# Line convolutions of a four-direction sweep: shared products of even and odd positions, one chain of four images

### Which function is being tuned?

```python
# x: (8, 64, 128, 128). A first block x = x + L0(gn(x)) is computed before; the part below is the second.
def _slice_conv(s, K, pad):                      # 9 taps along the line, 64 -> 64 channels
    kern = jnp.transpose(K[:, 0], (0, 2, 1))
    y = lax.conv_general_dilated(jnp.swapaxes(s, 1, 2), kern, (1,), [(pad, pad)])
    return jnp.swapaxes(y, 1, 2)

def step(prev, xi):                              # one line from the line before it
    new = xi + jax.nn.relu(_slice_conv(prev, K, pad))
    return (new, new)

y = jnp.transpose(x, (0, 2, 3, 1))
y = _sweep(y, kernel_td, PAD_W, False)           # 127 steps down the rows
y = _sweep(y, kernel_dt, PAD_W, True)            # 127 steps up
y = jnp.swapaxes(y, 1, 2)
y = _sweep(y, kernel_lr, PAD_H, False)           # 127 steps over the columns
y = _sweep(y, kernel_rl, PAD_H, True)            # and back
...
x = x + _L1_conv_ref(_gn(x), ...)                # the residual is x before the normalisation
```

### Which lines change?

A step of four images is now one chain. Positions of the packed line are taken in twins: with x the packed line of 64 columns and T0 to T4 the five matrices, the even output is (T0+T1) x[-1] + (T2+T3) x[+1] + T0 (x[-2]-x[-1]) + T2 (x[0]-x[+1]) + T4 x[+2], and the odd output is the same first two products plus T1 (x[0]-x[-1]) + T3 (x[+2]-x[+1]) + T4 x[+3]. `joint` holds T0+T1 and T2+T3 of each sweep and an identity. The two shared products go to the bank of the even outputs, ScalarE copies them to `shared`, and a matmul with the identity adds them to the bank of the odd outputs: 9 matmuls of 128 columns (4 images x 32 twins) per step. VectorE makes the odd positions of the new line, the differences `down` and `up`, and the even positions; ScalarE copies the last difference column (`edge`) and copies each line to `y` (`keep`, `turn`), and in TD it normalises the next rows between steps. In RL VectorE adds the residual to each column as soon as it is final (`final`). The residual comes in eight parts of 16 columns through three buffers, which hold the loaded rows in TD. `x1_rows` has another order of dimensions, with the images inside groups of eight positions. The output is stored in two parts, columns 64 to 127 of every row during RL and columns 0 to 63 after it, the latter from two DMA queues (SyncE's and ScalarE's); the rows of the second half are loaded during the end of RL.

```diff
-CHAINS = 2
-CB = HB // CHAINS
-N = CB * W2
+OCTS = 8
+OW = W2 // OCTS
+TWINS = W2 // 2
+N = HB * TWINS
...
-    x1s = nc.dram_tensor("x1_rows", (2, C, H, HALVES, PAIRS, W2), F32, kind="Internal").ap()
+    x1s = nc.dram_tensor("x1_rows", (2, C, H, HALVES, OCTS, PAIRS, OW), F32, kind="Internal").ap()
...
+            tap = taps[:, :, :].rearrange("p (s d) m -> p s d m", d=SHIFTS)
+            both = joint[:, 0:SWEEPS * 2, :].rearrange("p (s n) m -> p s n m", n=2)
+            for n in range(2):
+                nc.gpsimd.tensor_tensor(both[:, :, n, :], tap[:, :, 2 * n, :], tap[:, :, 2 * n + 1, :], ALU.add)
+            nc.gpsimd.tensor_copy(joint[:, SWEEPS * 2, :], matrix(M_ID)).then_inc(joint_ready, 1)
...
-        line = sb("line", [P, CHAINS, CB, W2 + 2 * MARGIN])
-        fresh = sb("fresh", [P, CHAINS, 2, CB, W2])
-        res = sb("res", [P, OUTS, 2, OUTBLOCKS, HB, SIDEW])
-
-        line_zero = sem("line_zero")
-        rows_in = [sem(f"rows_in{r}") for r in range(INFLIGHT)]
+        line = sb("line", [P, 2, HB, W2 + 2 * MARGIN])
+        down = sb("down", [P, HB, TWINS + 1])
+        up = sb("up", [P, HB, TWINS + 1])
+        down_base = sb("down_base", [P, HB, TWINS])
+        up_base = sb("up_base", [P, HB, TWINS])
+        shared = sb("shared", [P, HB, TWINS])
+        res = sb("res", [P, RESBUFS, 2, H2, HB, OW])
...
+            def share(q, number):
+                act.wait_ge(shared_done, number)
+                nc.scalar.activation(shared[:, :, :], sums(q), ACT.Copy).then_inc(shared_ready, 1)
+
+            def edge(q, number):
+                act.wait_ge(odd_ready, number)
+                nc.scalar.activation(down[:, :, TWINS:TWINS + 1], line[:, q, :, MARGIN + W2 - 1:MARGIN + W2],
+                                     ACT.Copy, scale=-1.0).then_inc(edge_ready, 1)
+
+            def keep(q, dst, src, number):
+                act.wait_ge(even_ready, number)
+                nc.scalar.activation(dst, src, ACT.Copy).then_inc(kept, 1)
+
+            def turn(q, i, hp, number):
+                act.wait_ge(even_ready, number)
+                blk = y[hp * C:(hp + 1) * C, bass.ds((i + 1) * BLOCK, BLOCK)]\
+                    .rearrange("p (b j a) -> p a b j", b=HB, a=2)
+                for dx in range(2):
+                    last = nc.scalar.activation(blk[:, dx], line[dx * C:(dx + 1) * C, q, :, MARGIN:MARGIN + W2],
+                                                ACT.Copy)
...
+            def store_low(s):
+                act.wait_ge(final_ready, (s + 1) * W)
+                for m in range(OUTS):
                     for p in range(PAIRS):
...
+                        act.dma_start(dst[1, :, rows, 0:SIDEW], src[:, p, rows, 0:SIDEW])\
+                            .then_inc(lower_out_act[m], 16)
...
+                edge(0, state(s, TD, 0))
+                for n in range(STEPS):
+                    share(side_of(TD, n % 2), steps(s, TD, n))
+                    if n >= 1:
+                        q = side_of(TD, (n - 1) % 2)
+                        keep(q, row(n).rearrange("p (b j) -> p b j", b=HB), inner(q), state(s, TD, n))
+                    k = n // LOADROWS + 1
+                    if n % 2 == 0 and k < LOADS:
+                        normalise(s, k, n % LOADROWS // 2)
+                    edge(side_of(TD, n % 2), state(s, TD, n + 1))
...
-            def step(sweep, c, parity, number):
-                pe.wait_ge(line_ready[c], number)
-                for d in range(SHIFTS):
-                    last = nc.tensor.matmul(sums(c, sweep, parity), taps[:, sweep * SHIFTS + d, :],
-                                            line[:, c, :, d:d + W2], start=(d == 0), stop=(d == SHIFTS - 1))
-                last.then_inc(sum_ready[c], 1)
+            def step(s, sweep, half, n):
+                q = side_of(sweep, half)
+                even, odd = sums(q), sums(2 + q)
+                before = 1 - q
+                tap = [taps[:, sweep * SHIFTS + d, :] for d in range(SHIFTS)]
+                now, sumno = state(s, sweep, n), steps(s, sweep, n)
+                pe.wait_ge(odd_ready, now)
+                nc.tensor.matmul(even, joint[:, 2 * sweep, :], every_other(before, -1), start=True, stop=False)
+                nc.tensor.matmul(even, joint[:, 2 * sweep + 1, :], every_other(before, 1),
+                                 start=False, stop=True).then_inc(shared_done, 1)
+                nc.tensor.matmul(odd, tap[4], line[:, before, :, MARGIN + 3:MARGIN + W2 + 2:2], start=True, stop=False)
+                pe.wait_ge(down_ready, now)
+                nc.tensor.matmul(odd, tap[1], down[:, :, 0:TWINS], start=False, stop=False)
+                pe.wait_ge(edge_ready, now)
+                nc.tensor.matmul(odd, tap[3], down[:, :, 1:TWINS + 1], start=False, stop=False)
+                pe.wait_ge(shared_ready, sumno)
+                nc.tensor.matmul(odd, joint[:, SWEEPS * 2, :], shared[:, :, :], start=False, stop=True)\
+                    .then_inc(odd_done, 1)
+                pe.wait_ge(up_ready, now)
+                nc.tensor.matmul(even, tap[0], up[:, :, 0:TWINS], start=False, stop=False, skip_group_check=True)
+                nc.tensor.matmul(even, tap[2], up[:, :, 1:TWINS + 1], start=False, stop=False, skip_group_check=True)
+                pe.wait_ge(even_ready, now)
+                nc.tensor.matmul(even, tap[4], line[:, before, :, MARGIN + 2:MARGIN + W2 + 1:2],
+                                 start=False, stop=True, skip_group_check=True).then_inc(even_done, 1)
...
-            def step(sweep, c, parity, src, dst, number):
-
-                dve.wait_ge(sum_ready[c], number)
-                nc.vector.scalar_tensor_tensor(out=inner(line, c), in0=sums(c, sweep, parity), scalar=0.0, in1=src,
-                                               op0=ALU.max, op1=ALU.add).then_inc(line_ready[c], 1)
-                nc.vector.scalar_tensor_tensor(out=dst, in0=sums(c, sweep, parity), scalar=0.0, in1=src,
-                                               op0=ALU.max, op1=ALU.add).then_inc(y_ready[c], 1)
+            nc.vector.memset(line[:, :, :, :], 0.0)
+            nc.vector.memset(up[:, :, 0:1], 0.0).then_inc(zero_done, 1)
+            dve.wait_ge(zero_done, 1)
+
+            def step(s, sweep, half, n, x, free=None):
+                q = side_of(sweep, half)
+                even, odd = sums(q), sums(2 + q)
+                xo, xe = x
+                after, sumno = state(s, sweep, n + 1), steps(s, sweep, n)
+                if free is not None:
+                    dve.wait_ge(kept, free)
+                dve.wait_ge(odd_done, sumno)
+                nc.vector.scalar_tensor_tensor(out=every_other(q, 1), in0=odd, scalar=0.0, in1=xo,
+                                               op0=ALU.max, op1=ALU.add).then_inc(odd_ready, 1)
+                dve.wait_ge(odd_ready, after)
+                nc.vector.tensor_tensor(down_base[:, :, :], every_other(q, -1), xe, ALU.subtract)
+                nc.vector.tensor_tensor(up_base[:, :, :], every_other(q, 1), xe, ALU.subtract)\
+                    .then_inc(base_ready, 1)
+                dve.wait_ge(even_done, sumno)
+                dve.wait_ge(base_ready, sumno)
+                nc.vector.scalar_tensor_tensor(out=down[:, :, 0:TWINS], in0=even, scalar=0.0,
+                                               in1=down_base[:, :, :], op0=ALU.max, op1=ALU.subtract)\
+                    .then_inc(down_ready, 1)
+                nc.vector.scalar_tensor_tensor(out=up[:, :, 1:TWINS + 1], in0=even, scalar=0.0,
+                                               in1=up_base[:, :, :], op0=ALU.max, op1=ALU.subtract)\
+                    .then_inc(up_ready, 1)
+                nc.vector.scalar_tensor_tensor(out=every_other(q, 0), in0=even, scalar=0.0, in1=xe,
+                                               op0=ALU.max, op1=ALU.add).then_inc(even_ready, 1)
...
+                def final(w, q, k, dx, j, number):
+                    dve.wait_ge(even_ready, number)
+                    r = res[:, (s * OCTS + k) % RESBUFS, dx, :, :, bass.ds(j, 1)].rearrange("p i b j -> p b (i j)")
+                    nc.vector.tensor_tensor(whole_col(w), inner(q), r, ALU.add).then_inc(final_ready, 1)
+
+                for k in range(OCTS):
+                    n = s * OCTS + k
+                    dve.wait_ge(res_in[n % RESBUFS], 16 * 4 * (n // RESBUFS + 1))
+                    if k == 0:
+                        final(W - 1, side_of(LR, 0), k, 1, OW - 1, state(s, RL, 0))
+                        step(s, RL, 0, 0, col_parts(W - 2))
+                        final(W - 2, side_of(RL, 0), k, 0, OW - 1, state(s, RL, 1))
+                    skip = 1 if k == 0 else 0
+                    with dve.Fori(0, OW - skip) as it:
+                        for half in range(2):
+                            m = it * 2 + (2 * OW * k - 1 + 2 * skip + half)
+                            w = it * -2 + (W - 1 - 2 * OW * k - 2 * skip - half)
+                            step(s, RL, 1 - half, m, col_parts(w))
```

(195 more changed lines are left out.)

170 lines of the change are left out of this document (71 added, 99 removed).

### What did one profiled run look like?

How to read it: one execution, slowest core, us unless ns; L and a number is a source line. 1 busy time by engine, 2 the same in 40 slices (tenths; PEclk the granted TensorE clock), 3 DMA queues, 4 the chain that set the end, 5 groups by cost and what they waited for, 6 DMA issues and landing times. The chain is left out here.

```text
span 3134.3 us, 59488 instructions
## 1 busy us (share of the span) xinstructions
PE 2775.7 (89%) x21646; PEld 2512.2 (80%) x21646; DVE 1821.1 (58%) x4907; ACT 673.3 (21%) x1513; POOL 445.2 (14%) x283
## 2 busy tenths in 40 slices
PE   5989966536999999999999996999999999999980
PEld 2435622216999999999999996999999999999980
DVE  6677399994444444466666663444444566666661
ACT  0166432226000555400000002200555300000000
POOL 0054177770000000000000403000000000000410
PEclk9999986867999999999999998999999999999995
DMA  6400057779600000000000418850000000000518
GB/s 269 173 17 1 28 160 210 209 207 266 96 3 0 0 0 0 0 0 0 0 0 0 76 31 241 215 80 0 0 0 0 0 0 0 0 0 0 86 35 200
DMA packets 445717, 204.17 MB, mean 65 GB/s; under 512 B 274928, under 2 KB 439024, under 8 KB 439408
## 3 DMA queue, kind: packets, MB, share of 16 engines
q1 hardware_dynamic: 445680, 203.75, 24.7%
HBM read 136.59 MB, written 67.11 MB: 65 GB/s over the span
## 5 line engine op out<-in xcount | busy, mean ns | idle before, releaser
L1056 PE MATMUL bank<-line,taps 128*128 128x128 f32 x20320 | 2274.8, 274 | 44.0 <-DVE line L1091 42.3
L1056 PEld LDWEIGHTS bank<-line,taps 128*128 128x128 f32 x20320 | 2273.9, 191 | 44.8 <-DVE line L1091 42.7
L1079 DVE SCALAR_TENSOR_TENSOR line<-bank,y 128x128 f32<-128x128 f32 x2032 | 675.4, 332 | 1059.5 <-PE bank L1056 1055.0
L1081 DVE SCALAR_TENSOR_TENSOR y<-bank,y 128x128 f32 (+1 forms) x1520 | 565.2, 372 | 0.0
L1036 ACT ACTIVATE y<-fresh 64x128 f32 (+1 forms) x1024 | 326.6, 319 | 655.1 <-DVE fresh L1081 649.1
L940 POOL TENSOR_TENSOR y<-y,res 128x1024 f32<-128x1024 f32 x50 | 124.5, 2523 | 2227.2 <-DVE y L1081 2122.4
L755 PE MATMUL bank<-z,c 128*128 128x512 f32 x256 | 174.7, 848 | 115.2 <-ACT g L783 111.8
L755 PEld LDWEIGHTS bank<-z,c 128*128 128x128 f32 x256 | 67.6, 276 | 221.5 <-ACT g L783 151.5
L1025 ACT ACTIVATE y<-y,gn_bias,gn_scale x128 | 93.7, 802 | 675.7 <-DMA y<-x_rows 674.5
L1081 DVE SCALAR_TENSOR_TENSOR fresh<-bank,y 128x128 f32<-128x128 f32 x512 | 143.2, 280 | 0.0
L855 DVE SCALAR_TENSOR_TENSOR x<-fly,xc 128x512 f32<-128x512 f32 x96 | 128.9, 1393 | 12.5 <-POOL fly L800 12.5
(11 more groups left out here) (143 smaller groups left out, 841.4 us busy)
## 6 DMA issues: line engine op xcount, KB each, us to landing
xb<-in_x SPq DMA_DIRECT2D x16, 2048.0 KB, 16.9
xc<-in_x SPq DMA_DIRECT2D x32, 1024.0 KB, 5.9
x_rows<-x SPq DMA_DIRECT2D x64, 512.0 KB, 7.6
y<-x_rows SPq DMA_DIRECT2D x32, 1024.0 KB, 8.4
res<-x_rows SPq DMA_DIRECT2D x512, 64.0 KB, 2.7
out<-y SPq DMA_DIRECT2D x128, 256.0 KB, 4.8
taps<-in_kern SPq DMA_DIRECT2D x1, 1280.0 KB, 5.3
mat<-in_mats SPq DMA_DIRECT2D x1, 384.0 KB, 7.6
```

Of the source, the lines that this page charges most:

```text
L1056: last = nc.tensor.matmul(sums(c, sweep, parity), taps[:, sweep * SHIFTS + d, :], line[:, c, :, d:d + W2], start=(d == 0), stop=(d == SHIF ...
L1079: nc.vector.scalar_tensor_tensor(out=inner(line, c), in0=sums(c, sweep, parity), scalar=0.0, in1=src, op0=ALU.max, op1=ALU.add).then_inc(l ...
L1081: nc.vector.scalar_tensor_tensor(out=dst, in0=sums(c, sweep, parity), scalar=0.0, in1=src, op0=ALU.max, op1=ALU.add).then_inc(y_ready[c], 1)
```

### What were the times without the change?

| what | us |
|---|---|
| time, median of 3 | 3136.21 |
| the profiled execution: its own time | 3136.05 |
| its span | 3134.3 |
| PE busy | 2775.7 (89%) |
| VectorE busy | 1821.1 (58%) |
| ScalarE busy | 673.3 (21%) |
| matmuls of the sweeps (L1056), instructions | 20320 |
| TensorE idle between the two halves, one wait (PE line L1056 for DVE line L1091) | 28.9 |
| start of the last residual sums (DVE L940) | 3044.01 |

### What was predicted before the run?

Expected the loop from `down_ready` through VectorE to bind, not TensorE's nine matmuls: rows -41, LR +41, RL +76, tail -40, pause -17, head +5 us, sum +24, 3160 us; 8 in 10 between 3040 and 3260.

### What happened to the run time?

The kernel now needs 13.4% more time.

The changed kernel takes 3555.29 us (median of 4 runs, 3551.9 to 3555.71) against 3135.68 us before: a ratio of 1.1336, 95% interval 1.1316 to 1.1355. It is slower by 420 us, and outside the range that was forecast.

A forecast was written before the change was run, and what follows sets the result against it.

The forecast's parts named there:

- nine matmuls: Sweep steps on TensorE: nine matmuls would take 2.01 us against 2.23 for ten, but only if one chain keeps TensorE full.
- the ring: Loop from `down_ready` through matmuls, odd result, differences and `down`: 2.15 us in rows (-41 us), 2.39 in LR (+41 us).
- outside the steps: Three terms beside the sweep steps: tail about -40 us, pause between the halves -17 us, head +5 us.
- The strongest way to the other side: VectorE's differences and self-waits cheaper, TensorE full in rows at 2.01 us, columns near 2.25: about 2977 us; faster 0.37.
- The residual in RL: VectorE's residual add in RL, some 0.6 us, starts the next odd result about 0.14 late: 2.53 us a step, +76 us.
- ScalarE's copy of the shared products: ScalarE's share copy in each step just fits, with about 0.2 us to spare.
- The end after the last step: Tail after the sweeps: only half of the output is left for the 94 us stretch, about -40 us.
- The pause between the halves: The 29 us between the two halves shrink to about 12, -17 us.
- The head: Before the sweeps: larger groups of stores cost +5 us.
- the 226 us: Saving over 1016 steps from nine matmuls at 2.01 us a step, only if one chain keeps TensorE full.

### Why was the prediction wrong?

**The main cause of the outcome.** The change puts four images into one chain in which VectorE's odd result, two differences and `down` stand in a row between TensorE's matmuls, with no second chain to fill the time. A step takes 2.51 us (DT) to 2.78 us (RL) where the kernel before took 2.23. Over 1016 steps that is 424 us. With the two differences taken out of that chain and the amount of work kept (they were made from the line before, and so were not the ones that the convolution needs), the kernel took 3156.85 us instead of 3555.29.

**The mechanism was forecast rightly.** The prediction said that nine matmuls (2.01 us) would not set the step, that a ring from `down` over three matmuls, the odd result and two differences to `down` would, and that TensorE would wait. The chain of waits shows this ring, piece for piece.

**The step that failed is the size of the ring.** It was put at 2.15 us in rows and 2.39 in LR; measured were 2.50 (one step of DT, chain of waits) and 2.74. Piece by piece in rows:

| piece of the ring | forecast | measured |
|---|---|---|
| three matmuls behind the wait for `down` | 0.83 | 0.95 |
| to the start of the odd result | 0.11 | 0.18 |
| odd result | 0.29 | 0.30 |
| VectorE waits for its own odd result | 0.05 | 0.13 |
| two differences | 0.48 | 0.50 |
| VectorE waits for its own differences | 0.05 | 0.09 |
| `down` | 0.29 | 0.30 |
| back to TensorE | 0.05 | 0.04 |

The operations themselves were right to 0.01 or 0.02 us. The time between them was taken too small: 0.26 us forecast for the four hand-overs, 0.44 measured, and the first matmul behind a wait was taken to run like one in a stream. The 0.05 us for VectorE's wait on itself came from no row. That wait, 0.13 us as measured, holds a register operation of the loop (0.05 us in the chain of waits) and the time around it: with all loops written out and constants in their place, this wait took 0.02 us and the kernel 3363.3 us, 192 less (the register operations of TensorE and ScalarE went with them). A pair of matmul instructions takes 0.22 us in a stream; behind a wait the next one started 0.33 us after it.

The sum turned on this: an error of 0.35 us in a ring is 356 us over 1016 steps. With 0.35 us more per step the forecast of 3160 us would have been 3516; the rest lies outside the steps, where the forecast was 48 us too low (the terms of the steps are rounded, so this adds up to within 10 us). The strongest way to the other side that was named, waits cheaper than estimated and TensorE full, was the opposite of what happened: the waits were dearer. (Its sum has a slip: 0.02 us over all 508 column steps is 10 us and not 5.)

**TD had a term that the prediction put at nothing.** It took DT and TD as alike. ScalarE normalises the next rows during TD, and in thirty steps of the two halves VectorE waits for it: they take 3.20 to 3.22 us and their neighbours 2.47 to 2.54, about 21 us in all. In the kernel before no step of TD but the first is longer than 2.4 us. This is read from the trace; no run moved that work.

**The residual in RL** was to cost 0.14 us a step more than LR. It cost 0.04: the operation took 0.62 us as estimated, but the ring around it was longer and hid it. It came to the surface when the ring was shortened: with the second difference moved behind `down`, RL rose to 2.89 us while LR fell to 2.50.

**ScalarE's copy of the shared products** was called just fitting. In DT it ended 0.52 us before the matmul that reads it (1301.32 + 0.28, matmul at 1302.12), so it was no limit there.

**Outside the steps** the forecast was -52 us and the trace shows -4. The end after the last step was right: half of the output was left for it, and it went from 91.0 to 44.8 us, -46 against -40. The other two terms were not. The pause between the halves was to shrink by 17 us and grew by 16. The trace shows why: ScalarE issues 32 stores itself, and only then normalises the first rows of the second half. Its timeline between the halves:

```profile
2121.56 38.28 ACTq L1091 DMA_DIRECT2D out<-y  x32
2160.03 2.93 ACT L1056 ACTIVATE y<-res,gn_bias,gn_scale 128x512 f32<-128x512 f32 x4 [40.69 <-issue]
```

One issue takes 1.2 us. The Trainium skill, page "DMA: Bandwidth & Descriptors", section "Issuing engines are not separate DMA queues", says that issuing from several engines saves only the sequencer's time for it, usually small beside the transfer; here that time, 38 us, is what the second half waits for. It was read from the trace and not tried. The head was to cost 5 us more and cost 26. With stores gathered over four pieces, one load of x was issued behind them and VectorE waited 6.27 us for it, and the last eight stores were issued from 731.2 to 745.2 us and kept the sweeps from starting until 753.7, while the statistics had been ready since about 742. This too is read from the trace alone.

**Why nine matmuls instead of ten brought nothing even without the ring.** With the differences out of the way, TensorE again sets the step in DT, at 2.13 us, 0.10 less than before; TD, LR and RL stand at 2.26, 2.22 and 2.43, and the kernel at 3156.85 us, still above the 3135.68 of before. RL, with VectorE's residual, costs 0.20 us a step more than before, and that alone is more than the 0.10 of DT gives back. No run with one chain came near the 226 us that one matmul less in each step is worth: the kernel before with one chain of four images took 4071.49 us. The change as a whole recovered 516 of the 936 us that giving up the second chain cost; 506 of them lie in the sweeps.

### What carries over to other kernels?

Where an engine is full because two independent chains hide each other's latency, count the ring of a single chain before giving one up, with every hand-over as a term of its own: here eight pieces, of which the four hand-overs came to 0.44 us and the restart of the matmuls to 0.12. Each piece counts as often as the loop runs. Take hand-over times from a place in the trace where the very same kind of wait occurs (an engine on itself, wait values from a loop's registers), and where there is none, give it a wide range rather than 0.05 us.

### What did the runs show of the hardware?

VectorE's wait for its own previous result is not free. Two of its operations of 128 columns without a wait start 0.21 us apart (1303.13 and 1303.34 in the timeline below); with a wait between them, 0.43 us apart (1302.70 and 1303.13).

```profile
1302.70 0.29 DVE L1184 SCALAR_TENSOR_TENSOR line<-bank,y 128x128 f32<-128x128 f32 x1 [0.79 <-PE bank L1154]
...
1303.13 0.29 DVE L1187 TENSOR_TENSOR down_base<-line,y 128x128 f32<-128x128 f32 x1
...
1303.34 0.28 DVE L1188 TENSOR_TENSOR up_base<-line,y 128x128 f32<-128x128 f32 x1
```

The Trainium skill, page "VectorE: DVE Perf Modes", section "The DRAIN you can't avoid", reports a chain of copies in which a semaphore after each cost nothing extra. On operations this short the trace differs: the wait doubles the distance, and 0.11 us of it went away when the wait value was a constant. The measurement decides.

The register operations of loops showed up on VectorE's part of the chain of waits twice in a step, in DT 0.08 or 0.10 us before the odd result and 0.05 before the differences. Issuing a store of 128 KB in 256-byte pieces kept ScalarE's sequencer for 1.2 us.
